# Keeping three row tiles in SBUF, 256-wide output blocks, and second-FFN passes moved into the attention stage

### What does this kernel compute?

```python
def ffn(x, qweight, scales, scaled_zeros, bias):       # O = I = 4096, 32 groups of 128
    w = (qweight.astype(f32) * scales + scaled_zeros).reshape(O, I)
    return einsum('bsi,oi->bso', x, w) + bias

def attn(x, w1, w2, b2, sparse_mask):                  # mask: a band around the diagonal
    a = einsum('ds,td->st', w1, w2) * sparse_mask      # 4096 x 4096, only the band is used
    return gelu(einsum('bds,st->bdt', x, a) + b2)

x = x + 0.5 * ffn(layernorm(x), ...)                   # x: (1, 8192, 4096) f32
x = x + attn(layernorm(x), ...)
x = x + 0.5 * ffn(layernorm(x), ...)                   # the same weights again
```

### What was edited?

x is loaded as whole rows in natural order, and the transposition of the first normalisation takes strided columns. Row tiles 0 to 2 stay in SBUF in three buffers `rows`, where the first FFN and the attention work on them in place; the other five travel by tile as before, in 1 KB lines. The first FFN has 16 blocks of 256 outputs, 128 passes; `W` holds two of these blocks, half of what it held. All of `q` for the first FFN is loaded after the prologue's normalisations, since the normalised rows `h1` take the place of the `q` buffers. `w1` has two buffers of half a block and `w2` three blocks in halves; their loads begin at the first microsecond, the first three band blocks are done in the prologue, and the rest every 4.2 passes. The gelu is written in place in PSUM. The second FFN starts with the output pair whose weights the first FFN left in `W`: these eight passes stand in the attention stage, one after each row, and their results leave from the row buffers. The other 56 passes follow, with a second weight buffer `Y` in the place of the band matrix.

```diff
+NBLK = 16
+F1_PASSES = NBLK * NJ
+F2_PASSES = 8 * NJ
+F1_UNITS = 4 * NBLK
+KEPT = 3
+LEFT = NJ - KEPT
+XT = 8
+B_EARLY = 3
+def b_after(S):
+    return (S - B_EARLY + 1) * 21 // 5
+B_AT = {b_after(S): S for S in range(B_EARLY, 32)}
...
-    W, W_at = at("W", 64 * 512, BF16, 2)
+    W, W_at = at("W", 64 * 256, BF16, 2)
+    rows, _ = at("rows", 3 * D, F32, 4)
+    xt, xt_at = at("xt", XT * 256, F32, 4)
...
-    w2s, _ = at("w2s", 4 * NC * SLOT, BF16, 2)
-    w1s, _ = at("w1s", 3 * 2048, BF16, 2)
+    w2s, _ = at("w2s", 3 * NC * SLOT, BF16, 2)
+    w1s, _ = at("w1s", 2 * 2048, BF16, 2)
+    lnrow, _ = at("lnrow", 2 * D, F32, 4, W_at)
+    h1, _ = at("h1", 2 * D, BF16, 2, q_at)
+    am, _ = at("am", 32 * WIN, BF16, 2, region)
+    Y, _ = at("Y", 64 * 256, BF16, 2, region)
...
                 def load_q(U):
-                    if U >= 2:
+                    if U == 0:
+                        sp.wait_ge(tr_pe[0], 28)
+                    elif U == 1:
+                        sp.wait_ge(tr_pe[0], 32)
+                    elif U == F1_UNITS:
+                        sp.wait_ge(a_pe, 56)
+                    elif U == F1_UNITS + 1:
+                        sp.wait_ge(a_pe, 64)
+                    else:
                         sp.wait_ge(dq_ok, 2 * (U - 1))
...
+                    if n == 124:
+                        sp.wait_ge(b_pe, 64)
+                        sp.wait_ge(am_st[0], 16 * 16)
+                        sp.wait_ge(am_st[1], 16 * 16)
+                        for h in range(4):
+                            sp.dma_start(
+                                out=am[:, h * 8 * WIN:(h + 1) * 8 * WIN].rearrange(
...
                 for j in range(NJ):
+                    if j < LEFT:
+                        sp.wait_ge(a_ev, 8 * (j + 1))
+                        sp.dma_start(out=x2d[j, :, 0:3584], in_=row(j, 0, 3584)
+                                     ).then_inc(row_st[j % 3], 16)
                         sp.wait_ge(h_ok[2], j + 1)
                         sp.wait_ge(sq3, 8 * (j + 1))
+                        sp.wait_ge(row_st[j % 3], 16 * (j // 3 + 1))
+                        sp.wait_ge(yk_st[j % 3], 16 * (j // 3 + 1))
+                        sp.dma_start(out=row(j), in_=x1d[j + 3]).then_inc(row_ld[j % 3], 16)
...
             def _(g):
+                def load_w2(T, h):
+                    if T >= 3:
+                        g.wait_ge(b_pe, 2 * (T - 2) + h + 1)
+                    o = (T % 3) * NC * SLOT + h * 16 * SLOT
+                    g.dma_start(out=w2s[:, o:o + 16 * SLOT],
+                                in_=w2[T, h]).then_inc(w2_ld[2 * (T % 3) + h], 16)
+                def load_w1(S, h):
+                    if S >= 1:
+                        g.wait_ge(b_pe, 2 * (S - 1) + h + 1)
+                    g.dma_start(out=w1s[:, h * 2048:h * 2048 + 2048],
+                                in_=w1[2 * S + h]).then_inc(w1_ld[h], 16)
...
             def _(t):
+                def f1_pass(n):
+                    b, j = n // NJ, n % NJ
+                    if n >= 4:
                         t.wait_ge(f_ev, n - 3)
+                    out = ps[n % 4][:, 0:256]
...
+                        if j == 0 and c % 4 == 0:
+                            t.wait_ge(dq_ok, 8 * b + c // 4 + 1)
+                        ins = t.matmul(out, hT_v[:, c, j * 128:(j + 1) * 128],
+                                       XY[0][:, b % 2, c, :], start=False, stop=(c == NC - 1))
...
                 for j in range(NJ):
-                    transposes(0, j, h1[j % 2], False)
+                    transposes(0, j, h1[:, (j % 2) * D:(j % 2) * D + D], True)
+                    if j in (1, 3, 5):
+                        b_block(j // 2)
                 for n in range(F1_PASSES):
-                    f_pass(n)
-                    if n % 2 == 1:
-                        b_block(n // 2)
+                    f1_pass(n)
+                    if n in B_AT:
+                        b_block(B_AT[n])
                 transposes(1, 0, h2, False)
                 a_row(0)
                 for s in range(1, NJ):
                     transposes(1, s, h2, False)
                     a_row(s)
                     transposes(2, s - 1, h3, True)
+                    f2_pass(s - 1)
                 transposes(2, NJ - 1, h3, True)
-                for i in range(F2_PASSES):
-                    f_pass(64 + i)
+                f2_pass(NJ - 1)
+                for i in range(NJ, F2_PASSES):
+                    f2_pass(i)
...
             def _(v):
                 def unit(U):
...
+                        if U == 0:
+                            v.wait_ge(h_ok[0], NJ)
+                        if b >= 2:
+                            v.wait_ge(f_pe, NJ * (b - 1))
...
+                        if k == 0:
+                            v.wait_ge(a_pe, 64)
+                        else:
+                            v.wait_ge(f_pe, F1_PASSES + NJ * k)
...
-                row_norm2(0)
+                moments2(4, NJ)
                 for r in range(NJ):
-                    evac_hT2(r, 32 + (8 * r - 4 if r else 0))
-                    if r + 1 < NJ:
-                        row_norm2(r + 1)
                     for k in range(8):
                         add3(8 * r + k)
                     v.wait_ge(sq3, 8 * (r + 1))
                     v.wait_ge(a_ev, 8 * (r + 1))
-                    moments(2, r, sum3, ssq3)
-                    norm(2, r, h3)
+                    moments(2, r, r + 1, sum3[:, 8 * r:8 * r + 8], ssq3[:, 8 * r:8 * r + 8])
+                    norm(2, r, r, h3)
+                    if r + 1 < NJ:
+                        norm2(r + 1)
+                    if r >= 1:
+                        evict2(r - 1)
+                unit(F1_UNITS)
+                unit(F1_UNITS + 1)
+                evict2(NJ - 1)
+                for V in range(2, 8):
+                    unit(F1_UNITS + V)
```

More of the change, by code:

```diff
@@ L15 @@
 NJ = 8
-NB = 8
 NC = 32
@@ L152, in build_nc, with row @@
     hT_v = hT[:].rearrange("p (c t) -> p c t", t=TOK)
[L153 to L162, removed]
+    w2_v = w2s[:].rearrange("p (s c t) -> p s c t", s=3, t=SLOT)
+    XY = [W[:].rearrange("p (h c t) -> p h c t", h=2, t=256),
+          Y[:].rearrange("p (h c t) -> p h c t", h=2, t=256)]
+    def row(j, lo=0, hi=D):
+        return rows[:, (j % 3) * D + lo:(j % 3) * D + hi]
@@ new lines, in lnsrc, with x1_tile, pair_of, x2_tile @@
+    def lnsrc(j, lo=0, hi=D):
+        if j < KEPT:
+            return row(j, lo, hi)
+        return lnrow[:, ((j - KEPT) % 2) * D + lo:((j - KEPT) % 2) * D + hi]
+    def x1_tile(n):
+        b, j = n // NJ, n % NJ
+        if j < KEPT:
+            return row(j, b * 256, b * 256 + 256)
+        m = left_index(n) % XT
+        return xt[:, m * 256:m * 256 + 256]
+    def pair_of(i):
+        p = i // NJ
+        return 7 if p == 0 else p - 1
+    def x2_tile(i):
+        p, j = i // NJ, i % NJ
+        if p == 0 or j >= LEFT:
+            P = pair_of(i)
+            return row(j, P * 512, P * 512 + 512)
+        w = (LEFT * (p - 1) + j) % 4
+        return xt2[:, w * 512:w * 512 + 512]
@@ L197, in load_mask @@
                     if S >= 2:
-                        sp.wait_ge(b_ev, S - 1)
+                        sp.wait_ge(b_ev, 3 * (S - 1))
                     sp.dma_start(out=mks[:, (S % 2) * WIN:(S % 2) * WIN + WIN],
                                  in_=mk[S]).then_inc(mk_ld[S % 2], 16)
[L202 to L219, removed]
+                for j in range(2):
+                    load_row(j)
                 load_mask(0)
                 load_mask(1)
-                for n in range(F1_PASSES):
[L223 to L230, removed]
@@ L233, in _ @@
[L233 to L246, removed]
@@ L247, in _ @@
-                for j in range(NJ):
[L248 to L253, removed]
+                for j in range(2, 6):
+                    load_row(j)
+                load_sz(0)
@@ new lines, in _ @@
+                load_sz(1)
+                load_mask(2)
+                load_row(6)
+                load_row(7)
+                for m in range(XT):
+                    load_x(m)
+                load_q(0)
+                load_q(1)
+                load_mask(3)
+                for U in range(2, 6):
+                    load_q(U)
+                for n in range(F1_PASSES):
+                    if n % 2 == 0 and 6 + n // 2 < F1_UNITS:
+                        load_q(6 + n // 2)
+                    if n % NJ >= KEPT:
+                        m = left_index(n) + 4
+                        if XT <= m < LEFT * NBLK:
+                            load_x(m)
+                    if n - 2 in B_AT and B_AT[n - 2] + 1 < 32:
+                        load_mask(B_AT[n - 2] + 1)
+                    if n % NJ == 0 and 2 <= n // NJ + 2 < NBLK:
+                        load_sz(n // NJ + 2)
+                    if n == 124:
[3 more added lines that the diff above has]
+                        for h in range(4):
+                            sp.dma_start(
```

(187 more changed lines are left out.)

427 lines of the change are left out of this document (177 added, 250 removed).

### Where does the old version spend its time?

The page is one execution under the profiler, slowest core; times in us unless marked ns, Lnnn a source line. Parts: engine busy times, 40 slices in busy tenths (PEclk is TensorE's granted clock), DMA queues, the critical chain, the costliest instruction groups (busy, mean ns, idle before and its releaser), DMA issues.

```text
span 1679.4 us, 19444 instructions; the slowest of 8 cores (1652.4 to 1679.4 us)
## 1 busy us (share of the span) xinstructions
PE 1292.3 (77%) x7008; PEld 666.2 (40%) x7008; DVE 870.8 (52%) x1114; ACT 182.4 (11%) x385; POOL 80.9 (5%) x128
## 2 busy tenths in 40 slices
PE   0215977949769598694974965666699999999999
PEld 0213433415434254242532533444444444444444
DVE  5776233435263343534344374554567777767840
ACT  1222000000000000000000003454600000000000
POOL 1111000000000000000000000000000000000000
PEclk9657998969879799797987987676799999999999
DMA  8468999999989999999999975435377767777741
GB/s 229 169 232 196 215 207 211 225 212 220 210 235 222 211 208 222 223 208 207 209 208 208 219 229 177 168 134 201 109 243 237 226 219 237 225 225 234 225 157 57
DMA packets 91086, 344.66 MB, mean 205 GB/s; under 512 B 9840, under 2 KB 22256, under 8 KB 67440
## 3 DMA queue, kind: packets, MB, share of 16 engines
q1 hardware_dynamic: 53696, 236.20, 46.0%
q0 software_dynamic: 14256, 70.42, 26.2%
q10 hardware_dynamic: 23040, 36.79, 5.9%
HBM read 360.24 MB, written 53.56 MB: 246 GB/s over the span
## 4 chain that ended last, share of the span: by engine, by line
DMA 49%; PE 30%; DVE 10%; issue 7%; ACT 2%; SPq 1%; DVEq 0%; ACTq 0%
PE ps L368 27%; DMA q<-qT 24%; DMA x1d<-xt 8%; DMA sz<-zeT 6%; DMA rows<-xp 4%; DMA rows<-x1d 3%; DVE W L562 3%; DMA x2d<-rows 2%; DVE qf L554 2%; DVE bn L524 2%; DVE h L537 1%; PE ps L359 1%; DVE rows L645 1%; DMA amd<-ams 1%; ACT junk L481 1%
## 5 line engine op out<-in xcount | busy, mean ns | idle before, releaser
L368 PE MATMUL ps<-W,hT 128*128 128x512 bf16 x4096 | 931.1, 385 | 152.9 <-DVE W L562 151.3
L368 PEld LDWEIGHTS ps<-W,hT 128*128 128x128 bf16 x4096 | 401.5, 99 | 659.3 <-issue 193.4
L554 DVE TENSOR_TENSOR qf<-q,sz 128x1024 f32<-128x1024 int32 x256 | 302.0, 1221 | 560.8 <-DMA q<-qT 489.1
L562 DVE TENSOR_TENSOR W<-qf,sz 128x1024 bf16<-128x1024 f32 x256 | 301.3, 1219 | 0.0
L348 PE MATMUL tp<-ident_bf,h 128*128 128x128 bf16 x768 | 85.7, 294 | 170.9 <-DVE h L537 106.5
L394 PE MATMUL pb<-w2s,w1s 128*128 128x276 bf16 (+2 forms) x1472 | 188.1, 288 | 27.3 <-DVE ams L597 14.6
L394 PEld LDWEIGHTS pb<-w2s,w1s 128*128 128x128 bf16 x1472 | 129.0, 99 | 87.0 <-issue 29.6
L348 PEld LDWEIGHTS tp<-ident_bf,h 128*128 128x128 bf16 x768 | 73.5, 144 | 183.2 <-issue 180.0
L464 ACT ACTIVATE junk<-xt 128x512 bf16<-128x512 f32 x64 | 40.3, 630 | 804.4 <-DVE xt L572 804.4
L653 DVE SCALAR_TENSOR_TENSOR xt<-ps,xt 128x512 f32<-128x512 f32 x64 | 44.1, 689 | 81.1 <-PE ps L368 80.7
L418 PE MATMUL ps<-am,hT 128*128 128x261 bf16 (+1 forms) x480 | 73.0, 304 | 0.0
(11 more groups left out here) (33 smaller groups left out, 206.7 us busy)
## 6 DMA issues: line engine op xcount, KB each, us to landing
q<-qT SPq DMA_DIRECT2D x128, 1024.0 KB, 9.4
w2s<-w POOLq DMA_DIRECT2D x32, 1104.0 KB, 18.5
w1s<-w POOLq DMA_DIRECT2D x64, 512.0 KB, 17.7
rows<-xp SPq DMA_DIRECT2D x8, 2048.0 KB, 8.7
xt<-xn SPq DMA_DIRECT2D x64, 256.0 KB, 12.9
x1d<-xt ACTq DMA_DIRECT2D x64, 256.0 KB, 12.6
rows<-x1d SPq DMA_DIRECT2D x8, 2048.0 KB, 8.5
x2d<-rows SPq DMA_DIRECT2D x8, 2048.0 KB, 6.7
```

The source lines that it names most:

```text
L368: ins = t.matmul(ps[n % 4][:], hT_v[:, c, j * 128:(j + 1) * 128], W[:, slot * 512:(slot + 1) * 512], start=False, stop=(c == NC - 1))
L554: v.tensor_tensor(qf[:, o:o + 1024].rearrange("p (c t) -> p c t", t=512), q[:, o:o + 1024].rearrange("p (c t) -> p c t", t=512), sc.to_bro ...
L562: v.tensor_tensor(W[:, slot * 512:(slot + 2) * 512].rearrange("p (c t) -> p c t", t=512), qf[:, o:o + 1024].rearrange("p (c t) -> p c t", ...
```

### What were the times without the change?

| what | value |
|---|---|
| device time, median of 3 runs | 1684.05 us (1676.68 to 1733.51) |
| the profiled execution: time, span of its slowest core | 1681.0 us, 1679.4 us |
| TensorE busy, share of the span | 1292.3 us, 77% |
| VectorE busy, share of the span | 870.8 us, 52% |
| bytes moved by DMA | 344.66 MB, 205 GB/s on average |
| dequantisation, per 1 MB unit: two L554 and two L562 operations | 1221 and 1219 ns each |
| `w2` and `w1` loads, from issue to landing, median | 18.5 and 17.7 us |
| `q` load, from issue to landing, median | 9.4 us |

### Faster or slower?

The edit saved 5.9% of the run time.

The changed kernel took 1582.0 us (median of 4 runs, 1579.3 to 1583.3), 0.9413 of the kernel before (95% interval 0.9370 to 0.9455): 5.9% faster. The profiled execution took 1583.3 us, its span was 1581.8 us. Some executions of either program were disturbed and slower; every ratio and every time given here is of undisturbed ones, which for the kernel before took 1676.7 and 1684.1 us.

What follows compares the result with a forecast made beforehand. Transfers were taken to bound the first 1000 us, TensorE the stretch after 1219 us, with attention's row cycle between. Sum: 1684 - 65 - 15 - 57 + 25 + 30 = 1602 us, range 1550 to 1670.

Steps and rivals of the forecast that it cites:

- Bytes removed before the end of the first FFN, 65 us: First stretch: x loads, x1 stores and q no longer moved there save 21 + 17 + 27 = 65 us of 920.
- Start of dequantisation and the lost w1 buffer, 25 us against it: First stretch: dequantisation starting only after eight normalisations, and w1 losing its spare buffer, together cost 25 us.
- Earlier start of attention, 15 us: Before attention: kept rows and the early load of the band matrix make its start about 15 us earlier.
- Row period left at 26.4 us with the pass inside: Attention: third row buffer shortens the cycle, passes and the next normalisation's wait lengthen it; period stays 26.4 us.
- Eight passes off the last stretch, 57 us, less 30 us of stall for the first new weights: Second FFN: eight passes of 7.12 us leave, saving 57 us; making the first new W blocks stalls an estimated 30 us.
- The way to the slower side: First FFN: w1/w2 loads await the current block, software queue's 440 us doubles, 33 us cycles; about 1735 us; slower 0.11.
- Band loads in the prologue use idle DMA time: Prologue: band loads there use DMA time that was idle; no separate size given.

### Why the forecast held

The forecast was 1602 us, and 1582.0 was measured. The main cause of the gain is that the first FFN is bound by its transfers and has 21 MB fewer of them: its earlier end makes 54 of the 98 us by which the profiled span is shorter. The rest is in equal parts the earlier start of attention (22 us) and the passes that moved into it (22 us net). With the traffic of the three kept row tiles alone put back (12.6 MB) the first FFN ended 66.5 us later and the kernel took 1647.4 us, 62% of the gain gone ((0.9780 - 0.9413) / (1 - 0.9413)). Point by point:

- *Bytes removed before the end of the first FFN, 65 us.* The mechanism was right and the size too small. The forecast priced each MB by its queue's share of DMA time, 3.27 us on the SP queue and 2.69 on the ACT queue, 3.1 on average. Where the engines are saturated, a MB put back made the first FFN end 5.3 us later (x and x1 tiles) and 4.8 us later (q units, 40 us for 8.4 MB); by the kernels' times it is 5.2 and 5.9. The inverse of the 210 to 215 GB/s that the stretch moves, 4.7 to 4.8 us, is at the lower end of these. At 215 GB/s the 21 MB are an estimated 98 us. The two runs wrote their added loads to DRAM instead of SBUF, so the price of a load into SBUF was not measured by itself, nor that of a MB taken away.
- *Start of dequantisation and the lost w1 buffer, 25 us against it.* Too small as well, and only partly for the reason given. The first 200 us move 193 instead of 207 GB/s (2.8 MB, 13 us at 215 GB/s), the 730 us behind them 210 instead of 215 (3.7 MB, 17 us), and 3.2 MB of band matrix are now loaded inside the stretch (15 us): 45 us together. 98 - 45 = 53 of the 54 us seen; being rate times time, this account has to close, and it tells where the time went but not why a rate fell. The forecast credited 33 us too little and charged 20 us too little; that these errors offset each other down to 13 us is luck. Not foreseen was that the selection matrix queues behind six band loads and holds TensorE for 65 us: with the constants loaded first the first 200 us moved 206 GB/s and the kernel took 1565.0 us. No cost of the lost w1 buffer was found: with a third buffer the kernel took 1590.5 us, and the wait moved from w1 to q and the masks. But that run had only six tiles of x, and its SP queue waited 107 us for x1 stores instead of 7, so a small gain may be hidden in it.
- *Earlier start of attention, 15 us.* It was 22 us: before, the store of the last part of the band matrix (13.4 us) and its reload (9.5 us) stood between the stages, 26.0 us in all; now 4.2 us stand there. No run tested this by itself.
- *Row period left at 26.4 us with the pass inside.* It became 25.6; the stage took 211.5 us instead of 205.6. With the passes cut to one matmul each the kernel was only 18 us faster (one execution, 1564.4 us), so the passes are mostly hidden, as forecast.
- *Eight passes off the last stretch, 57 us, less 30 us of stall for the first new weights.* Both held: 56 passes of 7.12 us are 399, and the 432.9 us measured leave 34, of which 30 are the first pass: it waits three times for VectorE (10.2, 7.3 and 7.3 us), and after each wait its 8 matmuls take 3.57 us instead of 1.89, at a granted clock of 0.60 over these 38 us. The terms of the 30 us were a little off and made up for each other: the eight units took VectorE 45 us (1138.6 to 1183.9) and not 39, as it also waited 6 us for q, while TensorE had 27 us of work queued (1122 to 1149) and not 20.
- *The way to the slower side: w1 and w2 loads that start only after the block before them.* The wait is in the trace, 26% of the chain, and it is all the idle time that TensorE has left between 200 and 930 us (97 us). But the time of the software queue, which carries these loads, did not double, as that way assumed: it was 448 us against 440 before. And w1 is not the limit of its own that was feared: with the traffic of the three kept tiles put back, the first FFN took 66.5 us longer while TensorE's waits for w1 stayed at 98 us; with the q units put back they rose to 115 us in 40 us. That removing this wait alone gains nothing is not shown, since the run with the third buffer had a new wait of its own. The 1735 us do not follow from the forecast's own terms either: a first stretch of 1060 us with the rest as forecast gives 1700 to 1715 us (1684 - 1000 or 987, - 15 - 57 + 30, + 1060).
- *Band loads in the prologue use idle DMA time.* Right on balance: the DMA engines were busy 0.74 of the first 200 us before and 0.80 after. With the loads and the three early band blocks held back until the last normalisation the kernel took 1591.3 us, 26 us more than the same kernel with them early (both with the constants first), although its first pass came 19 us sooner. How much of the 26 us is loads and how much TensorE's work on the three blocks stays open.

The Trainium skill, "DMA: Bandwidth & Descriptors", section "Issuing engines are not separate DMA queues", says that transfers started from different engines run on the same 16 DMA engines and interleave. The trace agrees: with 12.6 MB added to the other two queues, the software queue's unchanged 70.43 MB took 27.9% of 1647.9 us, 460 us, instead of 28.3% of 1581.8, 448 us. A queue's share is no price list: the SP queue's 199.5 MB took 639 us in the changed kernel and 664 us (42.5% of 1562.8) in the faster one with the constants first.

### What carries over to other kernels?

In a stretch where the DMA engines are saturated, price a MB at the inverse of the rate the stretch moves (here 4.7 to 4.8 us; MB put back cost 4.8 to 5.9), rather than by its queue's share, up to where the next engine becomes the limit. Charge against it whatever the change moves into the stretch or leaves idle at its start. When the chain of waits names one load there, ask whether it is slow or only last: here a third buffer for it moved the wait to other loads, and no gain was seen. Before large loads start "from the first microsecond", look at which small constant shares their queue and who waits for it.

### What did the runs show of the hardware?

- Work put into TensorE's gaps came partly free. With the moved passes the granted clock in attention was 0.89 (933 to 1149 us), and the sixteen transpositions that begin a row, right behind a pass, took 1.06 us; with the passes cut to one matmul it was 0.73 (931 to 1126 us), and the same transpositions, behind 3.3 us of idling, took 1.87 us. A row's transpositions and band multiplications took 10.6 us (984.16 to 994.77) against 12.0 (1002.38 to 1014.41). The Trainium skill, "TensorE: Matmul & The Clock Gate", section "Part 1: The HAM clock gate (the "warmup" mystery)", says that the throttled state is the default and activity releases it; the trace agrees, with 0.71 in attention before, 0.89 after and 0.73 without the passes.
- Halving the output block, and so doubling the weight loads of the first FFN, cost TensorE little: two passes of 256 columns take 7.20 us (starts at 926.11 and 929.71, 3.60 each), one pass of 512 columns 7.12 us.
